# Second bias of the experts as rows in SBUF, added in a tile's last sum, and other orders of the routing steps (a vision tower layer on one core)

## The chip, the core and the metric

The kernel runs on one core of a Trainium2 chip. The metric is the device time of one execution in microseconds (us). TensorE (PE) multiplies, VectorE (DVE), ScalarE (ACT) and GpSimd (POOL) do the rest, and transfers are issued by SyncE (SP), ScalarE and GpSimd.

## The reference, cut to what matters

16 images of 36 patches give 576 tokens of D = 256. They are embedded, pass one attention block, and then 16 experts of which each token takes 4:

```python
h = h + attention(layernorm(h))
x = layernorm(h)
logits = -sum((x[:, :, None, :] - keys) ** 2, axis=-1) + einsum('bld,ed->ble', x, rw) + rb
topv, topi = top_k(logits, 4)
w = softmax(topv, axis=-1)
hidden = gelu(einsum('bld,efd->blef', x, w1) + b1)
exp_out = einsum('blef,edf->bled', hidden, w2) + b2
fused = sum(w[..., None] * take_along_axis(exp_out, topi[..., None], axis=2), axis=2)
return h + fused
```

`b2` has one row of 256 numbers for each expert. It can be added in two ways: as a product of the tokens' weights of all experts (576 x 16) with `b2` (16 x 256), or to each chosen expert's result before that is weighted.

## The kernel before

**Front part.** The 576 tokens lie in 5 row tiles of 128 (the last of 64). After the embedding, attention goes in 8 steps of two images (`B // 2`). A step `t` is on TensorE `probs_T` (L1212, transposes of the probabilities), `out_T` of the step before (L1235), `scores(t + 2)` (L1199) and `attend` (L1224, the product with the values); ScalarE copies the transposed probabilities (L689), takes the exponential of the next step's scores (`softmax_exp`, L646) and copies the transposed results (`copy_OT`, L652); VectorE scales the scores and normalizes the result (L998, L999); GpSimd subtracts the maximum (L507).

**Routing** is done for three groups of row tiles, `GROUPS = [(0, 2), (2, 3), (3, 5)]`, here groups 0, 1 and 2, between these steps. Each engine has its own order, written out by hand, with lags counted in steps from the last attention step that a group needs. In this order the parts are: `project` (PE, L1247), `residual` with the statistics (DVE, L883, L752, L755), `inverse_std` (POOL, L474, L475, into `rstd`), `normal` (DVE: `norm2` and `lbx` at L892 to L894, and the normalized rows `xa` at L758), `rows2_T` (PE, L1260), `take_hT` (ACT, L660), `logits` (PE, L1267), `choose` (DVE, L906 to L930: logits in SBUF, the 4 largest, the one-hot table `hot`, its sum `M` and the running sum `cum`), `positions` (PE, L1276, L1277), `place` (DVE, L951 to L973: each copy's slot and weight). VectorE's order for a group is `residual` at lag 1, `normal` and `choose` at lag 2, `place` at lag 3. TensorE does at a lag of 3 `positions` and at 2 `rows2_T` ahead of that step's `attend`, and `logits` behind it. ScalarE does `take_hT` at the end of a step.

**Rows go to the experts in two ways.** GpSimd scatters all 20 pieces (5 row tiles, 4 choices) of `xa`, with slot, weight and token number behind each row, to `x_sorted` in HBM (`scatter`, L345). For the first three expert tiles this would be late, so ScalarE stores the rows in `x_rows` (`store_rows`, L667) and SyncE the notes (slots, weights, token numbers) in `x_notes` (L419); `find_rows` (DVE, L936), `select` (PE, L1325) and `name_rows` (DVE, L942, L944) make the list of the rows of expert tile 0, 1 and 2, and GpSimd gathers them (`take_rows`, L533), when all of `x_rows` has landed. Between its three gathers of rows and of notes stand the last scatters.

**Expert tiles.** There are 25 tiles here of up to 128 rows of one expert. TensorE transposes a tile (`tile_T`, L1357), multiplies by `w1` (`up`, L1368), ScalarE takes the gelu (L708), TensorE multiplies by `w2` (`down`, L1381). VectorE copies the transposed rows (`take_xT`, L1015), and in `take_y` finds each row's weight (L1054, L1057) and scales the result into `ysb`, which has two places (L1060). GpSimd adds `ysb` into `out` by an indirect transfer with addition (`add_rows`, L555) and waits for its landing before the next. `take_y(i)` waits for add i-2, and stands between `take_xT(i + 1)` and `take_xT(i + 2)`. Weights (2.05 MB a tile) go through a ring of 6 slots; SyncE loads the first six tiles' in the front part (L414, L415) and each later one's when its slot is free. The first six tiles are written out, the rest is a loop with the expert read from a table `tile_ei`.

**The second bias.** VectorE makes `Wf`, each token's weight by expert (L1020, L1021); `weights_T` (PE, L1338) transposes it, ScalarE copies it to `WT` (L716, L717), `bias_rows` (PE, L1347) multiplies with `b2_sb`, VectorE adds that to `h` (L1077), and SyncE stores `h` in `out` (L422). Only then may the first add start (`out_set`).

## Time and profile before

| what | us |
|---|---|
| median of 3 runs | 313.76 (311.87, 313.76, 314.46) |
| the profiled execution | 312.15 |
| its span on the core | 310.3 |
| TensorE busy | 271.9 (88%) |
| VectorE / ScalarE / GpSimd busy | 112.5 / 91.7 / 107.3 |

A profile is of one execution; the span runs from its first to its last instruction. In the rows shown below, "space<-ps" and the like name what is written and read: `space` is one region that holds by turns the tokens, the tables of the attention and of the expert tiles (`ysb` among them), `ps` is PSUM. A row of a timeline has its start, its duration, the engine, the line, the operation, the shapes and a count; in brackets, how long the engine stood idle before and what ended that. "SPq", "ACTq" are the sequencers that issue transfers; a transfer's landing is another time.

### The profile page before, as it was taken

What the parts mean: (1) busy time and instruction counts of PE and PEld (TensorE: products, weight loads), DVE (VectorE), ACT (ScalarE), POOL (GpSimd) and SP (SyncE); (2) the same over time, 40 slices, a digit from 0 to 9 for tenths busy, and PEclk for the clock granted to TensorE, in tenths of its full rate; (3) what the DMA queues carried; (4) which work ended last, traced back from release to release, by engine and by line L of the source; (5) the groups of instructions that cost most, each with busy time, mean ns of one, the idle gap of its engine ahead of it and who ended that gap; (6) DMA issues with size and microseconds to landing.
All of it is one profiled execution on the core that took longest, in us unless ns stands there. A gap on an engine that the chain in (4) does not pass through costs nothing.

```text
span 310.3 us, 6136 instructions
## 1 busy us (share of the span) xinstructions
PE 271.9 (88%) x2042; PEld 244.8 (79%) x2042; DVE 112.5 (36%) x357; ACT 91.7 (30%) x281; POOL 107.3 (35%) x119
## 2 busy tenths in 40 slices
PE   8998889995872499999999999999999999999910
PEld 8886767784751398999999999999999998889900
DVE  4799684668476673211111211111111111121100
ACT  3005524634222032332222222333233322222200
POOL 4278834814077675421111111011111111113130
PEclk9999999999695589999999999999999999999975
DMA  7976999999999424799999799989999998872210
GB/s 248 387 203 208 282 313 302 278 321 388 393 391 393 131 87 111 168 347 380 376 361 325 242 308 305 301 241 264 256 292 332 314 293 267 272 239 22 29 20 13
DMA packets 50706, 80.71 MB, mean 260 GB/s; under 512 B 3984, under 2 KB 22688, under 8 KB 50688
## 3 DMA queue, kind: packets, MB, share of 16 engines
q1 hardware_dynamic: 45008, 73.21, 72.3%
q0 software_dynamic: 4736, 6.13, 10.4%
q10 hardware_dynamic: 944, 1.13, 1.1%
q8 instruction: 11, 0.18, 0.2%
q14 instruction: 7, 0.06, 0.1%
HBM read 62.42 MB, written 18.04 MB: 259 GB/s over the span
## 4 chain that ended last, share of the span: by engine, by line
DMA 40%; PE 33%; issue 8%; DVE 6%; POOL 4%; POOLq 2%; SPq 2%; ACT 1%; ACTq 0%; DVEq 0%
DMA out<-space 33%; PE ps L1368 10%; PE ps L1381 9%; DMA space<-in_x_tok 3%; PE ps L1153 2%; PE ps L1163 2%; DMA x_rows<-xa 2%; PE ps L1224 2%; PE ps L1199 2%; POOL x_sorted L345 2%; PE ps L1212 2%; DVE stats L752 1%; POOL rstd L475 1%; DVE kspace L834 1%; DMA space<-x_rows,who_id 1%
## 5 line engine op out<-in xcount | busy, mean ns | idle before, releaser
L555 POOL DMA_INDIRECT out<-space x25 | 38.9, 1555 | 141.1 <-DVE space L1060 78.0
L1368 PEld LDWEIGHTS ps<-space,wslots 128*128 128x128 f32 x544 | 64.5, 195 | 4.2 <-DVE space L1015 2.2
L708 ACT ACTIVATE space<-ps,wslots 128x128 f32<-128x128 f32 x136 | 38.9, 369 | 96.5 <-PE ps L1368 96.5
L1368 PE MATMUL ps<-space,wslots 128*128 128x128 f32 x544 | 65.2, 279 | 2.0 <-DVE space L1015 2.0
L1381 PE MATMUL ps<-wslots,space 128*128 128x256 f32 x272 | 61.5, 379 | 0.0
L1381 PEld LDWEIGHTS ps<-wslots,space 128*128 128x128 f32 x272 | 50.4, 190 | 6.1
L1054 DVE SCALAR_TENSOR_TENSOR eqw<-space,mine 128x4 f32<-128x4 f32 x25 | 5.5, 220 | 76.6 <-DMA out<-space 76.6
L1368 PEld LDWEIGHTS ps<-space,kspace 128*128 128x128 f32 x256 | 29.8, 192 | 1.0 <-DVE space L1015 0.7
L1368 PE MATMUL ps<-space,kspace 128*128 128x128 f32 x256 | 30.0, 275 | 0.3 <-DVE space L1015 0.3
L708 ACT ACTIVATE space<-ps,kspace 128x128 f32<-128x128 f32 x64 | 18.3, 369 | 40.2 <-PE ps L1368 40.2
L1381 PE MATMUL ps<-kspace,space 128*128 128x256 f32 x128 | 29.0, 379 | 0.0
L1381 PEld LDWEIGHTS ps<-kspace,space 128*128 128x128 f32 x128 | 23.7, 190 | 2.9
L1015 DVE COPY space<-ps 128x256 f32<-128x256 f32 x25 | 10.5, 422 | 40.9 <-PE ps L1357 40.5
L1060 DVE TENSOR_SCALAR space<-ps,wrow 128x256 f32<-128x256 f32 x25 | 12.1, 484 | 31.2 <-PE ps L1381 30.7
L345 POOL DMA_INDIRECT x_sorted<-xa,sloti x20 | 19.7, 986 | 6.0 <-issue 6.0
L474 POOL TENSOR_SCALAR rstd<-mv 128x1 f32<-128x1 f32 (+1 forms) x18 | 5.3, 293 | 28.4 <-DVE mv L755 27.9
L689 ACT COPY space<-ps 128x512 f32<-128x512 f32 x16 | 8.6, 589 | 18.5 <-PE ps L1212 18.5
L507 POOL TENSOR_TENSOR space<-space,mx 128x576 f32<-128x576 f32 x8 | 9.2, 1154 | 12.6 <-DVE mx L874 12.5
L1133 PE MATMUL ps<-kspace,space 128*128 128x256 f32 x60 | 13.2, 380 | 0.2 <-DVE kspace L806 0.2
L1133 PEld LDWEIGHTS ps<-kspace,space 128*128 128x128 f32 x60 | 11.3, 190 | 2.0 <-issue 0.5
L475 POOL TENSOR_TENSOR rstd<-rstd,half_neg 128x1 f32<-128x1 f32 (+1 forms) x18 | 10.8, 598 | 1.6 <-POOL rstd L474 0.2
L1224 PEld LDWEIGHTS ps<-Vblk,space 128*64 128x64 f32 x256 | 9.2, 149 | 2.7 <-ACT space L689 1.8
(157 smaller groups left out, 294.5 us busy)
## 6 DMA issues: line engine op xcount, KB each, us to landing
wslots<-in_w1exp SPq DMA_DIRECT2D x17, 1028.0 KB, 7.4
wslots<-in_w2exp SPq DMA_DIRECT2D x17, 1024.0 KB, 9.9
x_sorted<-blank SPq DMA_DIRECT2D x1, 10600.0 KB, 41.4
kspace<-in_w1exp SPq DMA_DIRECT2D x8, 1028.0 KB, 6.8
kspace<-in_w2exp SPq DMA_DIRECT2D x8, 1024.0 KB, 8.9
space<-x_sorted SPq DMA_DIRECT2D x22, 132.5 KB, 3.7
space<-in_x_dim SPq DMA_DIRECT2D x5, 384.0 KB, 9.1
space<-in_x_tok SPq DMA_DIRECT2D x4, 384.0 KB, 9.1
```

Of the source, the lines that this page charges most:

```text
L345: pool.indirect_dma_start(out=x_sorted[:, :], out_offset=bass.IndirectOffsetOnAxis(ap=sloti[0:rows_of(t), t, k:k + 1], axis=0), in_=xa[0:r ...
L475: G.tensor_tensor(rstd[i][:, t0:t1], rstd[i][:, t0:t1], half_neg[:, 0:t1 - t0], ALU.pow).then_inc(rstd_ready[i], t1 - t0)
L507: G.tensor_tensor(S[:, u, :, :], S[:, u, :, :], mx[:, u, :, None].broadcast_to([P, HEADS, SEQ]), ALU.subtract).then_inc(s_sub, 1)
L555: pool.indirect_dma_start(out=out[:, :], out_offset=bass.IndirectOffsetOnAxis(ap=xg[:, k, AT_TOK:ROW_W].bitcast(u32), axis=0), in_=ysb[:, ...
L689: o = A.copy(PT[:, 4 * u:4 * u + 4, :], ps[:, 3 + u, :].rearrange("p (a n) -> p a n", n=P))
L708: o = A.activation(hid[:, k % 2, fc, :], ps[:, 2 * (k % 2) + half, f * P:(f + 1) * P], ACT.Gelu, bias=wslot(k)[:, b1_at(fc):b1_at(fc) + 1])
L1015: V.tensor_copy(xgT[:, k % 2, :, :], ps[:, 4, 0:D].rearrange("p (c n) -> p c n", n=P)).then_inc(xgT_ready, 1)
L1060: V.tensor_scalar(ysb[:, k % 2, :], ps[:, 5 + k % 2, 0:D], wrow[:, k % 2:k % 2 + 1], None, ALU.mult).then_inc(y_ready, 1)
L1133: o = mm(ps[:, emb_bank(t), 0:D], xT[:, t, c, :], gW[:, c, :], start=(c == 0), stop=(c == PCH - 1))
L1224: o = mm(ps[j * SLOT:(j + 1) * SLOT, 5, a * VW:(a + 1) * VW], PT[:, a, j * SLOT:(j + 1) * SLOT], Vblk[:, 2 * t + j, a, :], start=True, sto ...
L1368: o = mm(ps[:, 2 * (k % 2) + half, f * P:(f + 1) * P], wslot(k)[:, w1_at(c, fc):w1_at(c, fc) + P], xgT[:, k % 2, c, :], start=(c == 0), st ...
L1381: o = mm(ps[:, 5 + k % 2, 0:D], hid[:, k % 2, fc, :], wslot(k)[:, W1_COLS + fc * D:W1_COLS + (fc + 1) * D], start=(fc == 0), stop=(fc == F ...
```

## The change

The lines of the kernel behind the change are some lower than before; names are the same.

1. The bias products go: no `b2_sb`, `Wf`, `WT`, `weights_T`, `bias_rows`, no addition to `h`. Instead all 16 rows of `b2` are loaded to each of the 128 partitions (`b2_rows`, 16 KB each, 2.1 MB in all), into the place of the attention's values `Vblk`, once `o_ps` says that the last attention product is done. `take_y` makes `b2w`, the row of the tile's expert times the weight, and adds it in the tile's last sum. In the loop VectorE reads the tile's expert into a register.
2. `h` is stored in `out` once `residual` is done.
3. SyncE waits ahead of tile 5's weights until all of `x_rows` has landed. The stores of the notes go from SyncE to ScalarE, behind its last work of the routing.
4. VectorE: `norm2` and `lbx` are made by `shift_logits` from the variance itself, right after `residual` (for group 2 after `place` of group 1), and `choose` stands ahead of the row norms of `normal`.
5. TensorE: `positions` comes behind the step's `attend`; the count products of `cnt_ps` come behind the three `select`.
6. ScalarE: `take_hT` comes right behind the copies of the transposed probabilities. GpSimd: one scatter instead of two of row tile 1 ahead of `rstd` of group 2.

```diff
-            sp.dma_start(b2_sb[:, :], b2).then_inc(small_in, 16)
...
+                if i == RING - 1:
+                    sp.wait_ge(rows_out, 16 * ROW_TILES)
                 sp.dma_start(w1_runs(i), w1exp[i, :, :, :].rearrange("u p n -> p u n")).then_inc(w1_in[i], 16)
                 sp.dma_start(w2_runs(i), w2exp[i, :, :, :].rearrange("u p n -> p u n")).then_inc(w2_in[i], 16)
-            for t0, t1 in GROUPS:
-                sp.wait_ge(rows_ready, t1)
-                for t in range(t0, t1):
-                    sp.dma_start(x_notes[t * P:t * P + rows_of(t), :], xa[0:rows_of(t), t, D:ROW_W]).then_inc(notes_out, 16)
             for t in range(ROW_TILES):
-                sp.wait_ge(b2_out, t + 1)
+                sp.wait_ge(pr_out, t + 1)
                 sp.dma_start(out[t * P:t * P + rows_of(t), :], h[0:rows_of(t), t, :]).then_inc(out_set, 16)
+            sp.wait_ge(o_ps, B // 2)
+            sp.dma_start(b2_rows, b2.rearrange("e n -> (e n)").partition_broadcast(P)).then_inc(b2_in, 16)
...
-            scatter(pool, 1, (0, 1))
+            scatter(pool, 1, (0,))
             inverse_std(3, *GROUPS[2])
-            scatter(pool, 1, (2, 3))
+            scatter(pool, 1, (1, 2, 3))
...
-                    if t == last_attn(t1) + 2:
-                        take_hT(t0, t1)
...
                 o.then_inc(pt_ready, 1)
+                for t0, t1 in GROUPS:
+                    if t == last_attn(t1) + 2:
+                        take_hT(t0, t1)
...
+            act.wait_ge(rows_ready, ROW_TILES)
+            for t in range(ROW_TILES):
+                act.dma_start(x_notes[t * P:t * P + rows_of(t), :], xa[0:rows_of(t), t, D:ROW_W]).then_inc(notes_out, 16)
...
+            def shift_logits(t0, t1):
                 n = t1 - t0
                 ts = slice(t0, t1)
+                dve.wait_ge(var_ready[3], t1)
+                link(V.tensor_scalar(norm2[:, ts], mv[3][:, ts, 1], EPS, None, ALU.add))
+                link(V.reciprocal(norm2[:, ts], norm2[:, ts]))
+                link(V.tensor_tensor(norm2[:, ts], norm2[:, ts], mv[3][:, ts, 1], ALU.mult))
+                V.scalar_tensor_tensor(out=lbx[:, ts, :], in0=norm2[:, ts, None].broadcast_to([P, n, E]), scalar=-float(D),
+                                       in1=lbias[:, None, :].broadcast_to([P, n, E]), op0=ALU.mult, op1=ALU.add).then_inc(lbx_ready, n)
...
-                    for lag, parts in ((3, (place,)), (2, (normal, choose)), (1, (residual,))):
+                    for lag, parts in ((3, (place,)), (2, (choose, normal)), (1, (residual, shift_logits))):
...
-            link(V.tensor_tensor(tmp4[:, :, :, :], hot[:, :, :, :], xa[:, :, AT_W:AT_SLOT, None].broadcast_to(e4), ALU.mult))
-            V.tensor_reduce(Wf[:, :, :], tmp4[:, :, :, :].rearrange("p t k e -> p t e k"), X, ALU.add).then_inc(wf_ready, 1)
...
+                V.tensor_scalar(b2w[:, k % 2, :], b2_rows[:, e], wrow[:, k % 2:k % 2 + 1], None, ALU.mult).then_inc(dve_step, 1)
+                dve.wait_ge(dve_step, steps[0] + 3 * i + 3)
                 dve.wait_ge(y_ps, i + 1)
-                V.tensor_scalar(ysb[:, k % 2, :], ps[:, 5 + k % 2, 0:D], wrow[:, k % 2:k % 2 + 1], None, ALU.mult).then_inc(y_ready, 1)
+                V.scalar_tensor_tensor(out=ysb[:, k % 2, :], in0=ps[:, 5 + k % 2, 0:D], scalar=wrow[:, k % 2:k % 2 + 1],
+                                       in1=b2w[:, k % 2, :], op0=ALU.mult, op1=ALU.add).then_inc(y_ready, 1)
...
-                    take_y(i, k, bass.ds(i, 1))
+                    e = dve.value_load(tile_ei[0:1, bass.ds(i, 1)], min_val=0, max_val=E - 1)
+                    take_y(i, k, bass.ds(i, 1), bass.ds(e * D, D))
...
-                at_lag(t, 3, positions)
                 at_lag(t, 2, rows2_T)
                 attend(t)
+                at_lag(t, 3, positions)
...
-            weights_T()
...
-                if i == 0:
-                    bias_rows()
-                if i == 1:
-                    pe.wait_ge(b2_out, ROW_TILES)
```

TensorE in attention step 6, where `positions` of group 0 is due, before (L1212 are the transposes of the probabilities, L1224 is `attend`, L1247 `project` of group 1):

```order
L1212 MATMUL ps<-const,Pr 128x128 x8
L1235 MATMUL ps<-const,O 128x128 x2
L1276 MATMUL ps<-cum,ones 128x32
L1277 MATMUL ps<-M,const 128x32
L1224 MATMUL ps<-Vblk,space 64x34 x16
L1247 MATMUL ps<-wproj_sb,space 128x256 x2
```

and the same place now:

```order
L1211 MATMUL ps<-const,Pr 128x128 x8
L1234 MATMUL ps<-const,O 128x128 x2
L1223 MATMUL ps<-vspace,space 64x34 x16
L1275 MATMUL ps<-cum,ones 128x32
L1276 MATMUL ps<-M,const 128x32
L1246 MATMUL ps<-wproj_sb,space 128x256 x2
```

The two products of `positions` moved from ahead of `attend` to behind it.

VectorE between `place` of group 1 and the choice of group 2, before:

```order
L973 CAST sloti<-xa 128x4
L892 TENSOR_TENSOR norm<-mv,rstd 128x2
L893 TENSOR_TENSOR norm<-norm,rstd 128x2
L894 SCALAR_TENSOR_TENSOR lbx<-norm,lbias 128x32
L758 TENSOR_SCALAR xa<-h,mv,rstd 128x256 x2
L906 SCALAR_TENSOR_TENSOR L<-key_sum,mv,ps 128x16 x2
```

and now:

```order
L975 CAST sloti<-xa 128x4
L888 TENSOR_SCALAR norm<-mv 128x2
L889 RECIPROCAL norm<-norm 128x2
L890 TENSOR_TENSOR norm<-norm,mv 128x2
L891 SCALAR_TENSOR_TENSOR lbx<-norm,lbias 128x32
L908 SCALAR_TENSOR_TENSOR L<-key_sum,mv,ps 128x16 x2
```

The two row norms (L758) left this place and stand now behind the last operation of the choice, and what makes `lbx` no longer reads `rstd`.

ScalarE in step 5, before (L689 copies the transposed probabilities, L646 is the next exponential, L660 is `take_hT` of group 0):

```order
L689 COPY space<-ps 128x512 x2
L646 ACTIVATE Pr<-space 128x16x36
L652 ACTIVATE space<-ps,col 128x72 x2
L660 COPY space<-ps 128x2x256
L689 COPY space<-ps 128x512 x2
```

and now:

```order
L683 COPY space<-ps 128x512 x2
L656 COPY space<-ps 128x2x256
L642 ACTIVATE Pr<-space 128x16x36
L648 ACTIVATE space<-ps,col 128x72 x2
L683 COPY space<-ps 128x512 x2
```

The copy of the transposed rows moved ahead of the exponential.

## Rows read from the trace of the kernel before

**Rows 1.** The page, chain that ended last: shares of the span by line.

```profile
DMA out<-space 33%; PE ps L1368 10%; PE ps L1381 9%; DMA space<-in_x_tok 3%; PE ps L1153 2%; PE ps L1163 2%; DMA x_rows<-xa 2%; PE ps L1224 2%; PE ps L1199 2%; POOL x_sorted L345 2%; PE ps L1212 2%; DVE stats L752 1%; POOL rstd L475 1%; DVE kspace L834 1%; DMA space<-x_rows,who_id 1%
```

**Rows 2.** Busy times of a stage: PE, PEld, DVE, ACT, POOL; clock, DMA share, GB/s.

```profile
200.00:220.00 20.00, 20.00 (x142) 18.92 (x142) 3.87 (x12) 6.87 (x24) 4.65 (x3) 1.00 0.85 258
```

**Rows 3.** Timeline of GpSimd: adds 0, 1, 5, 18 and 24 of 25.

```profile
124.85 1.66 POOL L555 DMA_INDIRECT out<-space  x1 [3.21 <-DMA out<-h]
129.00 1.58 POOL L555 DMA_INDIRECT out<-space  x1 [2.50 <-DMA out<-space]
...
158.07 1.54 POOL L555 DMA_INDIRECT out<-space  x1 [5.38 <-DMA out<-space]
...
266.66 1.55 POOL L555 DMA_INDIRECT out<-space  x1 [7.04 <-DVE space L1060]
...
300.10 1.55 POOL L555 DMA_INDIRECT out<-space  x1 [3.74 <-issue]
```

**Rows 4.** Timeline: last sums of tiles 1, 5, 24 (VectorE), two issues of SyncE.

```profile
127.31 0.48 DVE L1060 TENSOR_SCALAR space<-ps,wrow 128x256 f32<-128x256 f32 x1 [2.78 <-PE ps L1381]
...
156.29 0.48 DVE L1060 TENSOR_SCALAR space<-ps,wrow 128x256 f32<-128x256 f32 x1 [2.79 <-PE ps L1381]
...
240.23 0.35 SPq L443 DMA_DIRECT2D space<-x_sorted  x1
...
242.31 0.38 SPq L437 DMA_DIRECT2D wslots<-in_w1exp  x1
...
296.17 0.48 DVE L1060 TENSOR_SCALAR space<-ps,wrow 128x256 f32<-128x256 f32 x1 [2.11 <-PE ps L1381]
```

**Rows 5.** Timeline, attention steps 5 to 7: TensorE and ScalarE.

```profile
70.92 1.13 PE L1224 MATMUL ps<-Vblk,space 128*64 128x34 f32 x32
...
72.46 0.68 ACT L646 ACTIVATE Pr<-space 128x576 f32<-128x576 f32 x1 [2.28 <-POOL space L507]
...
75.01 1.07 PE L1212 MATMUL ps<-const,Pr 128*128 128x128 f32 x8
...
76.12 1.07 ACT L689 COPY space<-ps 128x512 f32<-128x512 f32 x2 [2.08 <-PE ps L1212]
...
79.23 1.93 PE L1224 MATMUL ps<-Vblk,space 128*64 128x34 f32 x32
...
88.52 1.97 PE L1247 MATMUL ps<-wproj_sb,space 128*128 128x256 f32 x8 [0.67 <-issue]
```

**Rows 6.** Timeline of VectorE in the last group: row norms, first and last operation of `choose`.

```profile
95.05 0.74 DVE L758 TENSOR_SCALAR xa<-h,mv,rstd 128x256 f32<-128x256 f32 x2
95.71 0.35 DVE L906 SCALAR_TENSOR_TENSOR L<-key_sum,mv,ps 128x16 f32<-128x16 f32 x2
...
98.45 0.17 DVE L930 TENSOR_TENSOR cum<-cum,M 128x16 f32<-128x16 f32 x1
```

**Rows 7.** Timeline of TensorE: `select(0)`, and the bias products of tile 0.

```profile
102.17 0.38 PE L1325 MATMUL ps<-about,space 128*128 128x2 bf16 x5
...
117.34 2.42 PE L1347 MATMUL ps<-b_sb,WT 16*128 16x256 f32 x10
```

**Rows 8.** Timeline of GpSimd: a scatter, the first gather, the last scatter.

```profile
94.62 1.07 POOL L345 DMA_INDIRECT x_sorted<-xa,sloti  x1 [0.19 <-issue]
...
103.90 0.99 POOL L533 DMA_INDIRECT space<-x_rows,who_id  x1 [1.88 <-DMA x_rows<-xa]
...
120.74 0.90 POOL L345 DMA_INDIRECT x_sorted<-xa,sloti  x1 [0.30 <-issue]
```

**Rows 9.** The chain that ended last, in order: start, duration (the second DMA is the gather).

```profile
96.18 7.14 DMA x_rows<-xa
...
103.90 2.76 DMA space<-x_rows,who_id
```

**Rows 10.** Transfers from 80 to 125 us: GB/s in 40 slices; a landing.

```profile
GB/s 387 396 408 403 383 385 387 385 389 383 400 397 405 396 419 395 384 369 350 258 191 61 62 55 123 80 157 121 4 87 68 101 4 60 60 4 97 315 211 44
...
x_sorted<-xa,sloti POOLq DMA_INDIRECT x20, 4.9
```

65 lines of the change are left out of this document (20 added, 45 removed).

## The prediction

> **What bounds the kernel now.** I read the chain that ended last first. A third of the span is the transfer "out<-space" [rows 1]: the 25 tile results that GpSimd adds into `out` one after another, each waiting for the landing of the one before. The busy times by stage show TensorE full from 200 to 220 us at 2.4 GHz [rows 2], so it looks like the bound. The starts of the adds say otherwise [rows 3]. Add 0 waited for `out<-h`; add 1 starts at 129.00, and from there each add waits for its predecessor's landing. The four steps from add 1 to add 5 take 7.3 us each. In the loop it is 8.4 (158.07 to 266.66, 13 steps), with some 1.3 us of GpSimd's own branches between a landing and the next start. TensorE is ahead: its last result is summed by 296.65 (296.17 + 0.48), and add 24 starts at 300.10 [rows 3, 4]. What shortens the kernel is what brings add 1 forward, as long as TensorE comes forward too: result 5 is ready at 156.77 [rows 4] and add 5 starts at 158.07, so the adds can gain at most 1.3 more than TensorE.
>
> **Before the first tile, attention steps 5 to 7.** TensorE stands still twice because of its order [rows 5]. (a) The logits of group 0 are ready to go when the attention product ends (70.92 + 1.13 = 72.05), but ScalarE copies their rows behind an exponential, and the transposes of step 6 (75.01) wait behind them. Now the copy stands ahead of it; the transposes wait only for the exponential (72.46 + 0.68 = 73.14) and for logits of 1.1 us, and start near 73.25: 1.75 us earlier. (b) `positions` waited for VectorE's choice, and the attention product of step 6 stood behind it (79.23), though its input was copied by 77.2 (76.12 + 1.07). Now the product goes first, at 77.2 - 1.75 = 75.45, and `positions` follows at about 76.6. That is 3.8 us less; the positions themselves and a later `place` give some back, and the last projection (88.52) moves by about 3.4. What is late next is `positions`: VectorE needs 2.9 us from the logits (95.71 to 98.62 in group 2 [rows 6]), so from 73.4 to 76.3, just in time. The four small operations of `shift_logits` (some 0.2 each, 0.8 us) stand ahead of scores that GpSimd, busy with step 6, can't take earlier anyway.
>
> **The last routing group.** VectorE did `norm2`, `lbx` and two row norms (95.05) ahead of the logits (95.71) [rows 6], after a wait for GpSimd's `rstd`. Now: variance known at 92.35 - 3.4 = 88.95; `place` of group 1 1.3; `shift_logits` 0.8; the choice starts at 91.0 instead of 95.71, 4.7 us earlier. The norms follow it, so the rows are ready at 94.6 instead of 95.8: 1.1 us earlier only. The count products (two pairs, 1.1 us) no longer stand ahead of `select(0)` at 102.17 [rows 7]: with them the first list of rows is there 4.7 + 1.1 = 5.8 us earlier, near 97.3.
>
> **The first gather.** It started at 103.90, when `x_rows<-xa` landed after 7.14 us [rows 8, 9]. This landing comes just when the backlog of weights runs out: the core moves about 390 GB/s until 102.5 us and then falls to 61 (slices of 1.1 us from 80) [rows 10]. The change holds tile 5's weights back (2.05 MB, 5.3 us at 390 GB/s) until these rows have landed, so the backlog ends near 97.5, and the rows, issued near 95.1, land at about 98. GpSimd then is the last: its first 12 scatters begin 3.5 earlier (82.2), five take 6.6, `rstd` 1.1 from 88.95, the other seven 1.27 each, and end at 99.1. First gather at 99.5: 4.4 earlier. Its landing took 2.76 on idle queues [rows 9]; now tile 5's weights, `out<-h` and 2.1 MB of bias rows are in flight. Bounds: 2.76, and 7.14 as `x_rows<-xa` had in the backlog. The nearest row is GpSimd's own indirect transfer of the same size under load, the scatter, 4.9 [rows 10]; I take it. Tile 0's rows at 104.4 instead of 106.66: 2.3 earlier, 4.4 and 0 at the bounds.
> The 7.14 us were on a queue of its own beside the weights' [rows 9]. By the Trainium skill (DMA: Bandwidth & Descriptors, Queues, rings and completion order) a DMA engine takes turns between its queues packet by packet, so a gather should hardly wait for another queue's weights. The row does not agree. By the rule TensorE would gain 2.1 us more, but the adds only 0.2, since GpSimd's scatters hold add 0 (below).
>
> **Products removed.** The bias products (117.34, 2.35 us of path) [rows 7] and the five transposes of the weights (0.55) stood in TensorE's row without a gap: 2.9 us. TensorE is 2.3 + 2.9 = 5.2 us earlier from tile 1 on.
>
> **GpSimd's side of add 1.** From the first gather (103.90) to the end of the last scatter (120.74 + 0.90) GpSimd issues without pause, 17.7 us [rows 8]. New: 99.5 + 17.7 = 117.2, plus up to 1.5 for `x_notes`, now stored by ScalarE under load (issued until 102.3, landing 3 to 5 later, wanted at 106): 1.0 taken. `out<-h` no longer waits for the bias and is long there. Add 0 starts near 118.2 instead of 124.85 and takes 4.15 as before: 122.4; result 1 is ready at 127.79 - 5.2 = 122.6. Add 1 at 122.6 instead of 129.00: 6.4 us earlier. Result 5 at 151.6 and add 5 at 151.7 fit. All later adds move by the same 6.4.
>
> **What is added in each tile.** VectorE gets `b2w`, a 128x256 multiplication in SBUF (nearest: the norms, two in 0.74 [rows 6], one alone up to 0.56), a second operand in the last sum (0 to 0.1 on 0.48) and, in the loop, a register load of the expert. SyncE has two such loads between 240.58 and 242.31 [rows 4], so at most 0.87 each. Of these 1.4 us nothing is on the path of the adds: VectorE is busy 3.87 us of 20 [rows 2], and a sum is begun when the add two before it has landed. They also delay the transpose copy behind them and so TensorE, whose last result would come at 298.0 instead of 296.65; add 24 wants it about 0.8 us ahead of 300.10. That is the cover; without it the cost would be up to 1.4 us, once. The bias rows: 4.7 MB from 98 us on (weights, `out<-h`, bias) take 12 us at 390 GB/s and land near 112, wanted at 114.5 by the first sum. At the 258 GB/s that the core moves in the stage of [rows 2] it would be 18 us, near 116, still ahead of GpSimd at 118.
> One cost may be on the path: `b2w` runs while GpSimd writes an add's descriptors (1.55 us each [rows 3]). Before, the two row norms from 95.05 ran across the scatter of 94.62, which took 1.07 instead of the 0.96 of most [rows 6, 8]. So 0 to 0.11 for each of 24 adds, 0 to 2.6; most scatters show 0.02, I take 0.5 in all.
> The Trainium skill (SBUF — State Buffer, SBUF: two separate sides) calls such a pass an exclusive lock on the ports that GpSimd needs for its descriptors, which would then wait for the whole operation. The 1.07 us does not bear that out, but it is one case; by the rule it is rival 2.
>
> **The sum.** -6.4 + 0.5 = -5.9 us: span 304.4 for 310.3, and 312.15 - 5.9 = 306.2 for the profiled execution. The three runs have a median of 313.76, 1.6 above it; a run of the new kernel should lie between what the one and the other give, 306.2 and 307.9, or a little to the upper side: I predict 307.4.
>
> **Rivals.**
> 1. The gather queues behind the weights, 7.14 us. Tile 0 starts when it does now; TensorE gains only 2.9, the adds 2.9 + 1.3 = 4.2, less 0.5: about 310. For it: 4.7 MB are put exactly where the queues were idle. Against: the weights are issued barely a us ahead of the gather. 18 in 100.
> 2. Slower: `b2w` stops GpSimd's descriptors in each add. The price is 24 x 0.44 (mean of the five norms) = 10.6 us against 6.4 gained: 310.3 + 4.2 = 314.5 of span, a time of about 317. From 0.27 us an add it eats the gain, from 0.4 the kernel is slower by 1%. For it: both start from the landing of an add and fall together. Against: the 1.07. 10 in 100.
> 3. The bias rows land late: SyncE issues them behind weights and `out<-h`, and 128 partitions read the same 16 KB. VectorE waits with the first sum, and behind it stands the copy of tile 2. Each us past 118 is lost; at 124 the gain is gone (about 313). For it: no such transfer is in the trace. 6 in 100.
>
> **How the numbers follow.** The forecast has 66 in 100, with a range of its own of 304.5 to 309.3 (gather from 2.76 to 6, descriptors 0 to 2.6, the runs' own spread of 2.6). A measurement tells about 1% from no change, 3.1 us. Faster by over 1% is below 310.6: nearly all of the forecast (0.64), 0.11 of rival 1, 0.02 of rival 3: 0.77. Within 1%: the rest of rival 1, half of 3, a part of 2, 0.15. Slower 0.08. The range 304.0 to 312.0 leaves out most of rival 2, part of 3 and a larger gain than I see.
>
> **What would show it.** Right: the attention product of step 6 near 75.5, the last projection near 85, the first gather near 99.5 behind GpSimd's scatters and not behind `x_rows<-xa`, no products between the tiles, add 0 near 118, add 1 near 122.6, and from there the same steps of 7.3 and 8.4. Wrong: adds in the loop longer than 1.55 us on GpSimd or further apart than 8.4, a gather of 7 us, VectorE waiting for the bias rows, or TensorE's last result later than the landing of add 23.

## The result: 0.8% faster, against 2% forecast

| | before | changed |
|---|---|---|
| median of 20 runs (us) | 313.81 | 311.76 |
| ratio, with its 95% interval | | 0.9919 (0.989 to 0.9948) |
| the profiled execution | 312.15 | 309.71 |
| its span | 310.3 | 307.8 |
| forecast (range) | | 307.4 (304.0 to 312.0) |

The changed kernel is faster, by 2.1 us of median and 2.5 us by the ratio and the spans, where the forecast wanted some 6. Its median lies inside the range, at the upper end. A median here is over all runs, while a ratio compares only those runs of each kernel that lie within 1.5% of its fastest, so the two can differ by up to 0.9%.

**TensorE before the first tile.** The timeline of TensorE in the changed kernel (L1223 is `attend`, L1246 `project`, L1320 `select(0)`, L1338 the first transposes of a tile, L1349 `up`, L1362 `down`):

```profile
74.68 1.13 PE L1223 MATMUL ps<-vspace,space 128*64 128x34 f32 x32 [0.94 <-ACT space L683]
...
82.50 1.75 PE L1246 MATMUL ps<-wproj_sb,space 128*128 128x256 f32 x7 [0.67 <-issue]
...
93.89 0.36 PE L1320 MATMUL ps<-about,space 128*128 128x2 bf16 x5 [1.28 <-DVE space L938]
...
106.15 0.69 PE L1338 MATMUL ps<-const,space 128*128 128x128 f32 x2 [7.45 <-DMA space<-x_rows,who_id]
107.45 5.41 PE L1349 MATMUL ps<-space,wslots 128*128 128x128 f32 x32 [0.61 <-DVE space L1018]
112.70 0.38 PE L1338 MATMUL ps<-const,space 128*128 128x128 f32 x2
...
119.94 0.38 PE L1338 MATMUL ps<-const,space 128*128 128x128 f32 x2
```

The attention product of step 6 starts at 74.68 for 79.23 and the last projection at 82.50 for 88.52 [rows 5]: 6.0 us earlier. `select(0)` is 8.3 earlier [rows 7]. Then TensorE waits 7.45 us for the first gather and starts tile 0 at 106.15; before, the gather landed at 106.66 [rows 9], 0.5 us later. The list of rows came early and the rows themselves did not.

**GpSimd and the loads around it.** The timeline of GpSimd in the changed kernel (L345 scatters, L529 gathers, L551 adds):

```profile
94.89 1.45 POOL L345 DMA_INDIRECT x_sorted<-xa,sloti  x1 [0.30 <-DVE who_id L946]
...
98.54 0.99 POOL L529 DMA_INDIRECT space<-x_rows,who_id  x1 [0.51 <-DMA x_rows<-xa]
...
108.91 0.98 POOL L529 DMA_INDIRECT space<-x_notes,who_id  x1 [4.27 <-DMA x_notes<-xa]
...
118.96 0.90 POOL L345 DMA_INDIRECT x_sorted<-xa,sloti  x1 [0.30 <-issue]
120.16 1.66 POOL L551 DMA_INDIRECT out<-space  x1 [0.30 <-issue]
125.14 1.58 POOL L551 DMA_INDIRECT out<-space  x1 [3.32 <-DMA out<-space]
...
155.22 1.54 POOL L551 DMA_INDIRECT out<-space  x1 [5.62 <-DMA out<-space]
...
264.23 1.56 POOL L551 DMA_INDIRECT out<-space  x1 [7.01 <-issue]
...
297.55 1.55 POOL L551 DMA_INDIRECT out<-space  x1 [3.77 <-issue]
```

The issues of ScalarE and SyncE meanwhile:

```profile
97.78 3.28 ACTq L702 DMA_DIRECT2D x_notes<-xa  x5
...
98.29 0.37 SPq L412 DMA_DIRECT2D kspace<-in_w1exp  x1
...
99.31 3.88 SPq L416 DMA_DIRECT2D out<-h  x5
103.24 0.61 SPq L418 DMA_DIRECT2D vspace<-in_b  x1
```

Its transfers from 80 to 125 us (KB each, us to landing):

```profile
vspace<-in_b SPq DMA_DIRECT2D x1, 2048.0 KB, 13.6
...
x_notes<-xa ACTq DMA_DIRECT2D x1, 2.2 KB, 9.0
```

and the chain of waits that ended last:

```profile
92.50 5.78 DMA x_rows<-xa
98.28 0.26 issue
98.54 7.57 DMA space<-x_rows,who_id
```

The first gather starts 5.4 us earlier than in [rows 8], and lands after 7.57 us instead of 2.76 [rows 9]. Of the 5.4, 4.8 are gone there. A third thing stands in its place on GpSimd: a wait of 4.27 us for `x_notes`. So add 0 starts 4.7 earlier and add 1 3.9 earlier than in [rows 3]. Add 24 is 2.55 earlier, which is the difference of the two spans.

### The profile page after: what moved, and what is told of

Same layout as the page of the kernel before. It is cut to its first block, busy times and chain, and to the rows that moved or that the text cites. A ratio compares the mean times of both kernels' runs of the same rounds, so it can differ in the third digit from the quotient of the medians.

```text
span 307.8 us, 6247 instructions
## 1 busy us (share of the span) xinstructions
PE 267.0 (87%) x2027; PEld 240.6 (78%) x2027; DVE 118.3 (38%) x379; ACT 91.4 (30%) x279; POOL 108.2 (35%) x119
## 4 chain that ended last, share of the span: by engine, by line
DMA 45%; PE 30%; issue 9%; DVE 8%; POOLq 2%; POOL 1%; ACT 1%; SPq 1%; ACTq 0%; DVEq 0%
DMA out<-space 38%; PE ps L1349 8%; PE ps L1362 7%; DMA space<-in_x_tok 3%; DMA space<-x_rows,who_id 2%; PE ps L1198 2%; PE ps L1152 2%; PE ps L1162 2%; PE ps L1223 2%; PE ps L1211 2%; DMA x_rows<-xa 2%; DVE stats L748 2%; PE ps L1246 1%; DVE kspace L830 1%; PE ps L1234 1%
## 5 line engine op out<-in xcount | busy, mean ns | idle before, releaser
L551 POOL DMA_INDIRECT out<-space x25 | 38.9, 1558 | 140.3 <-issue 113.1
L1349 PEld LDWEIGHTS ps<-space,wslots 128*128 128x128 f32 x544 | 64.6, 196 | 6.2 <-DVE space L1018 4.6
L1349 PE MATMUL ps<-space,wslots 128*128 128x128 f32 x544 | 65.6, 280 | 3.6 <-DVE space L1018 3.6
L1362 PE MATMUL ps<-wslots,space 128*128 128x256 f32 x272 | 61.5, 379 | 0.0
L1362 PEld LDWEIGHTS ps<-wslots,space 128*128 128x128 f32 x272 | 50.4, 190 | 6.1
L1349 PEld LDWEIGHTS ps<-space,kspace 128*128 128x128 f32 x256 | 29.8, 192 | 1.3 <-DVE space L1018 0.9
L1349 PE MATMUL ps<-space,kspace 128*128 128x128 f32 x256 | 30.0, 275 | 0.5 <-DVE space L1018 0.5
L1362 PE MATMUL ps<-kspace,space 128*128 128x256 f32 x128 | 29.0, 379 | 0.0
L1362 PEld LDWEIGHTS ps<-kspace,space 128*128 128x128 f32 x128 | 23.7, 190 | 2.9
L345 POOL DMA_INDIRECT x_sorted<-xa,sloti x20 | 20.5, 1024 | 6.0 <-issue 5.7
L1060 DVE SCALAR_TENSOR_TENSOR space<-ps,wrow,b2w 128x256 f32<-128x256 f32 x25 | 12.1, 484 | 19.0 <-PE ps L1362 18.5
L1338 PE MATMUL ps<-const,space 128*128 128x128 f32 x50 | 9.8, 280 | 7.4 <-DMA space<-x_rows,who_id 7.4
L683 ACT COPY space<-ps 128x512 f32<-128x512 f32 x16 | 8.6, 589 | 13.6 <-PE ps L1211 13.6
L1338 PEld LDWEIGHTS ps<-const,space 128*128 128x128 f32 x50 | 6.3, 145 | 7.6 <-DMA space<-x_rows,who_id 7.6
## 6 DMA issues: line engine op xcount, KB each, us to landing
vspace<-in_b SPq DMA_DIRECT2D x1, 2048.0 KB, 13.6
```

Source lines behind the costliest of these rows:

```text
L345: pool.indirect_dma_start(out=x_sorted[:, :], out_offset=bass.IndirectOffsetOnAxis(ap=sloti[0:rows_of(t), t, k:k + 1], axis=0), in_=xa[0:r ...
L551: pool.indirect_dma_start(out=out[:, :], out_offset=bass.IndirectOffsetOnAxis(ap=xg[:, k, AT_TOK:ROW_W].bitcast(u32), axis=0), in_=ysb[:, ...
L683: o = A.copy(PT[:, 4 * u:4 * u + 4, :], ps[:, 3 + u, :].rearrange("p (a n) -> p a n", n=P))
L1060: V.scalar_tensor_tensor(out=ysb[:, k % 2, :], in0=ps[:, 5 + k % 2, 0:D], scalar=wrow[:, k % 2:k % 2 + 1], in1=b2w[:, k % 2, :], op0=ALU.m ...
L1338: o = tr(ps[:, 4, c * P:(c + 1) * P], xg[:, k, c * P:(c + 1) * P], ident)
L1349: o = mm(ps[:, 2 * (k % 2) + half, f * P:(f + 1) * P], wslot(k)[:, w1_at(c, fc):w1_at(c, fc) + P], xgT[:, k % 2, c, :], start=(c == 0), st ...
```

## The experiments

Times are compared with the kernel before on the same chip in the same session; e1 to e4, e5 to e8, e9 to e12 and e13 to e16 are a session each. "Steps" is add 1 to add 24. It is 171.1 us before and 172.4 in the changed kernel.

**e1: hold the stream back.** SyncE sends the bias rows, `out<-h` and tile 5's weights only once the three gathers have landed. The notes stay.

```diff
+            for i in range(FIRST):
+                sp.wait_ge(found_in[i], 16)
             sp.wait_ge(o_ps, B // 2)
             sp.dma_start(b2_rows, ...)
...
+            for i in (RING - 1,):
+                sp.dma_start(w1_runs(i), ...)
```

> Edit: SyncE issues the bias rows, the stores of h and tile 5's weights (4.7 MB, in this order) only when the three gathers have landed. Stream theory (these bytes are what the first gather waits for, 7.6 us from 98.54 to 106.15): the gather lands in about 3 us, tile 0 starts near 102, 5 us earlier; the notes land before 105, so GpSimd's wait of 4.3 us goes, the last scatter ends near 116 instead of 119.9, and add 1 starts near 120.5 instead of 125.1. Time 4 to 5 us below the changed kernel, ratio to before 0.975 to 0.98. Rivals (small note pieces, or GpSimd's own last scatters ahead of the gather): the gather still takes 6 us or more, time as the changed kernel, 0.99.

Measured: 311.31, ratio 0.9883 (0.983 to 0.9935). The gather still takes 6.0 us. The timelines of TensorE and GpSimd:

```profile
104.98 0.69 PE L1341 MATMUL ps<-const,space 128*128 128x128 f32 x2 [6.21 <-DMA space<-x_rows,who_id]
...
105.45 0.97 POOL L532 DMA_INDIRECT space<-x_notes,who_id  x1 [0.38 <-DMA x_notes<-xa]
...
119.18 1.66 POOL L554 DMA_INDIRECT out<-space  x1 [2.65 <-DMA out<-h]
125.67 1.58 POOL L554 DMA_INDIRECT out<-space  x1 [4.83 <-DMA out<-space]
```

The wait for the notes falls from 4.27 to 0.38 us, so the stream was what made them late. But what was held back now comes under add 0: `out<-h` is late, add 0's own landing takes 6.5 us, and add 1 is where it was.

**e2: hold the notes back.** ScalarE stores the notes once the gathers have landed. The stream stays.

```diff
             act.wait_ge(rows_ready, ROW_TILES)
+            for i in range(FIRST):
+                act.wait_ge(found_in[i], 16)
             for t in range(ROW_TILES):
                 act.dma_start(x_notes[...], ...)
```

> Edit: ScalarE stores the notes (five stores of 36-byte rows, issued 97.8 to 101) only after the three gathers have landed. Small-pieces theory (between 98 and 102 us the queues are busy at 0.7 to 0.8 but move only 110 to 127 GB/s): the gather lands 3 us sooner, near 103, and TensorE starts earlier; the notes are later, though, so GpSimd waits for them until about 109 to 112 and add 1 does not gain. Stream theory: the gather lands at 105 to 106 as in the changed kernel, the notes at 112 or later, and the kernel is 2 to 4 us slower than the changed one.

Measured: 321.92, ratio 1.0213 (1.0149 to 1.0278). The gather takes 6.0 us here as well, and the notes, stored at 108.18 beside 4.7 MB, hold GpSimd up:

```profile
105.28 0.69 PE L1340 MATMUL ps<-const,space 128*128 128x128 f32 x2 [6.57 <-DMA space<-x_rows,who_id]
...
119.00 0.97 POOL L529 DMA_INDIRECT space<-x_notes,who_id  x1 [13.69 <-DMA x_notes<-xa]
...
130.22 1.66 POOL L551 DMA_INDIRECT out<-space  x1 [0.30 <-issue]
```

Neither load alone explains the 7.6 us. Either of them is enough for 6.

**e3: the old orders.** The new bias part and SyncE's new order stay, and the orders of edits 4 to 6 of the change are undone: `normal` ahead of `choose`, `positions` ahead of `attend`, the count products ahead of `select`, `take_hT` last, two scatters ahead of `rstd`. `shift_logits` stays, right ahead of `normal`.

```diff
+            normal(*GROUPS[2])
             choose(*GROUPS[2])
-            normal(*GROUPS[2])
...
+                at_lag(t, 3, positions)
                 at_lag(t, 2, rows2_T)
                 attend(t)
-                at_lag(t, 3, positions)
```

> Edit: the bias rows and SyncE's new order stay, but the orders of the routing on TensorE, VectorE, ScalarE and GpSimd go back. My reading is that the new orders bring all of the gain up to the gather (5.4 us) and the removed products 2.9 us, of which the queues took back most. Then this kernel has the gather's start back at 104 to 105 and its long landing, tile 0 near 112 instead of 107.5, less of nothing behind it, and is slower than before: ratio 1.00 to 1.015. Rival (the orders were given back anyway, only the products count): time as the changed kernel, 0.99.

Measured: 322.87, ratio 1.027 (1.0226 to 1.0315). The timeline of GpSimd:

```profile
105.39 0.99 POOL L529 DMA_INDIRECT space<-x_rows,who_id  x1 [2.14 <-DVE who_id L945]
...
121.12 0.97 POOL L529 DMA_INDIRECT space<-x_notes,who_id  x1 [9.46 <-DMA x_notes<-xa]
...
132.34 1.66 POOL L551 DMA_INDIRECT out<-space  x1 [0.30 <-issue]
```

Without the early list of rows, the notes are stored behind the stream (at 107.56, and it sets out from 101.66 on) and meet all of it, and the bias part costs 2.7%. The orders are what makes the change pay.

**e4: the second bias left out of the sums.** No `b2w`, no second operand, no register load of the expert; the output lacks the second bias.

```diff
-                V.tensor_scalar(b2w[:, k % 2, :], b2_rows[:, e], wrow[...], None, ALU.mult)
...
+                V.tensor_scalar(ysb[:, k % 2, :], ps[:, 5 + k % 2, 0:D], wrow[...], None, ALU.mult)
```

> Left out: the second bias (b2w, its addition and the register load in the loop); its rows are still loaded. Loop theory (the steps of the adds from 1 to 24 took 172.4 instead of 171.1 us because b2w runs against the descriptors of the adds and delays VectorE): add 24 stands 171.1 or less behind add 1, time 1.3 us below the changed kernel or more. Rival (the difference is the scatter of single steps, 0.5 to 1 us each): the same time within 0.3%.

Measured: 312.84, ratio 0.9866 (0.9829 to 0.9904). Its profile is of a long execution (314.56), so the 173.4 us of its steps decide nothing. The ratio is 0.5% below the changed kernel's 0.9919 (0.989 to 0.9948), but the intervals overlap: open here, and taken up again in e11.

**e5: the changed kernel again**, on another chip.

> The changed kernel, unaltered, as the measure for this call: ratio to before 0.985 to 0.995, first gather near 98.5 landing 6 to 7.6 us later.

Measured: 313.61, ratio 0.9949 (0.9879 to 1.0019). The profiled execution took 316.22, so its rows are not compared here.

**e6: quiet gathers.** e1 and e2 together (`out<-h` ahead of the bias rows), and GpSimd does its last eight scatters ahead of the three gathers of notes.

```diff
-            scatter(pool, 3, (0, 1))
+            scatter(pool, 3)
+            scatter(pool, 4)
             pool.wait_ge(notes_out, 16 * ROW_TILES)
-            take_rows(0, x_notes, slice(D, ROW_W), notes_in[0])
-            scatter(pool, 3, (2, 3))
...
+            for i in range(FIRST):
+                take_rows(i, x_notes, slice(D, ROW_W), notes_in[i])
```

> Edit: the stores of the notes and then the stores of h, the bias rows and tile 5's weights wait for the three gathers; GpSimd does its eight last scatters first and gathers the notes behind them. Either one alone (bytes held back, notes held back) left the gather at 6.0 us. Two-causes theory (the small note pieces and the stream each slow it, one is enough): the gather lands in about 3 us, tile 0 starts at 103 instead of 107.5, the last scatter does not wait and add 0 starts near 116; 4 us or more below the changed kernel, ratio to before 0.975 to 0.98. Queue theory (the gather stands behind GpSimd's own last scatters): it still takes 6 us; tile 0 near 106, but add 0 near 116 to 117, so 1 to 3 us below the changed kernel.

Measured: 307.29, ratio 0.9883 (0.9837 to 0.993), the lowest median of its session.

```profile
98.83 0.99 POOL L532 DMA_INDIRECT space<-x_rows,who_id  x1 [0.58 <-DMA x_rows<-xa]
...
101.65 0.69 PE L1340 MATMUL ps<-const,space 128*128 128x128 f32 x2 [2.72 <-DMA space<-x_rows,who_id]
...
109.28 0.38 PE L1340 MATMUL ps<-const,space 128*128 128x128 f32 x2
...
119.05 0.22 DVE L1054 SCALAR_TENSOR_TENSOR eqw<-space,mine 128x4 f32<-128x4 f32 x1 [8.85 <-DMA space<-x_notes,who_id]
...
121.21 1.73 POOL L551 DMA_INDIRECT out<-space  x1 [5.07 <-DVE space L1062]
125.79 1.60 POOL L551 DMA_INDIRECT out<-space  x1 [2.85 <-DMA out<-space]
```

The gather is there after 2.8 us, as before the change, and tile 0 starts 4.5 us earlier than in the changed kernel. Tile 1 starts 3.4 earlier (109.28 for 112.70). GpSimd is through at 116.14 (115.20 + 0.94), yet add 0 waits 5.07 us: the first sum lacks the notes. Add 1 is no earlier than in the changed kernel. I took the bias rows for the cause. But they were issued at 106.71 and took 11.1 us, so they were there at 117.8, ahead of the notes, and e14 says the same. The gather of rows is not always 2.8 with the same quiet: up to the first product of TensorE it is 2.8 in e10, 2.9 in e14, 3.2 in e13, 3.7 in e11 and 4.2 in e9, and stays below the 6.0 of e1 and e2 in all.

**e7: do GpSimd's own scatters delay the gather?** The four scatters of row tile 2 go behind the gathers of rows.

```diff
             scatter(pool, 1, (1, 2, 3))
-            scatter(pool, 2)
...
+            scatter(pool, 2)
             scatter(pool, 3, (0, 1))
```

> Edit: the four scatters of row tile 2 stand behind the three gathers instead of ahead of them; notes and SyncE's stream as in the changed kernel. Queue theory: with GpSimd's queue empty the gather lands in 3 to 4 us, TensorE starts tile 0 near 103. Stream and small-pieces theories: 6 to 7.6 us as before, TensorE starts near 107. In either case add 0 is some 4 us later, since the four scatters are not hidden any more.

Measured: 310.91 in one run. GpSimd stood idle 6.08 us ahead of the gather, so its queue had nothing fresh in it, and the gather took from 98.20 to 104.20 all the same: 6.0. In e6 all scatters stood ahead of it, and it took 2.8. So its own scatters don't explain what it takes beyond 2.8; whether they add the last 1.6 under load, one run can't say (the changed kernel itself shows 7.1 to 7.8).

**e8: the orders alone.** The kernel before with edits 4 to 6, and the bias products, the notes on SyncE and the weights as they were. The edit is that of e3 the other way round, with `shift_logits` added.

> The kernel before with the new orders of the routing on TensorE, VectorE, ScalarE and GpSimd, and nothing else. The attention steps should gain their 6 us (last projection near 82.5), but tile 5's weights stay ahead of the stored rows, which should land when the backlog runs out, near 102.5, so the first gather starts near 103 (103.9 before), on quieter queues: tile 0 gains 1 us, the scatters end 4 us earlier. Ratio 0.99 to 1.00: the orders alone bring little. Rival (the orders are the whole gain and the bias part brings none): 0.985 or less.

Measured: 309.82, ratio 0.9931 (0.989 to 0.9972). The timelines of GpSimd and TensorE:

```profile
100.14 0.99 POOL L533 DMA_INDIRECT space<-x_rows,who_id  x1 [2.78 <-DMA x_rows<-xa]
...
116.16 2.42 PE L1353 MATMUL ps<-b_sb,WT 16*128 16x256 f32 x10
...
123.15 1.66 POOL L555 DMA_INDIRECT out<-space  x1 [5.49 <-DMA out<-h]
```

The orders alone reach the ratio of the whole change. Here add 0 waits for the products, at 123.15; the changed kernel does without them and starts it at 120.16. The stored rows, expected near 102.5, were there at 99.88: issued at 93.45, they took 6.43 us (7.12 in e16). In the changed kernel, which holds tile 5's weights back for them, they take 5.78 (6.21 and 6.38 in e12 and e15). So by these profiles the holding back buys less than a us.

**e9 and e11: e6 with the weights last, with and without the bias in the sums.** In e9 tile 5's weights also wait for the bias rows; e11 is e9 with e4's edit, so its output lacks the second bias.

```diff
+            sp.wait_ge(b2_in, 16)
             for i in (RING - 1,):
                 sp.dma_start(w1_runs(i), ...)
```

> Edit: as the kernel with quiet gathers, and tile 5's weights wait until the bias rows have landed. There add 0 waited until 121.21 for the first sum, which waited for the bias rows, sent together with the weights. Theory: the bias rows land near 112, add 0 starts when GpSimd is through with its scatters and notes, near 116.3, add 1 near 121 instead of 125.8; 4 to 5 us below the kernel with quiet gathers, ratio to before 0.965 to 0.975. Rival (the landing of the bias rows is set by themselves, 16 KB read 128 times): add 0 stays near 120, time within 1 us of that kernel.

> Left out: the second bias in the sums (b2w, its addition, the register load), on the kernel with quiet gathers and tile 5's weights last. Loop theory (b2w costs the adds something, up to 1.3 us in all): 1 us or more below that kernel. Rival (VectorE's addition is hidden): the same within 0.3%.

Measured: e9 312.15, 0.9935 (0.9896 to 0.9973); e11 312.7, 0.986 (0.9795 to 0.9925). The bias rows, issued at 106.86 with little beside them, let the weights go at 118.06 only: 11.2 us for 2 MB. The weights then fall on add 0, whose landing stretches from 4.6 us in e6 to 7.9. Add 0 starts at 121.08 as in e6, not at 116.3: the first sum waits here too for the gather of notes, which takes 6.1 us from 112.84 with the bias rows in flight. The steps are 170.3 in both, so making `b2w` in each tile costs the adds nothing that shows there. The ratio without it is 0.75% lower, as e4's was 0.5% lower; but both pairs of intervals overlap, and the medians of e9 and e11 are the other way round, so a cost of that size is neither shown nor excluded.

**e10: quiet gathers, with the bias products.** e8 with e6's holding back.

> The kernel before with the new orders and the same quiet gathers (tile 5's weights and all notes behind them, GpSimd's scatters ahead of the notes), but the bias still as products. If the bias rows are worth what I took (2.9 us of TensorE, h stored early): gather 2.8 us, tile 0 at 102 to 103, the products end near 112, h is stored near 117, add 0 near 119 to 120, add 1 near 124, so 2 to 3 us above the kernel with the bias rows and tile 5's weights last; ratio 0.975 to 0.985. Rival (the bias part is worth nothing): the same time as that kernel.

Measured: 313.06, 0.9936 (0.989 to 0.9982). In its profile the front part ran late (first gather at 102.19), so that its adds say little; the ratio is e8's, and e9's as well.

**e12, e15: the changed kernel twice more; e13: e6 again; e16: e8 again.**

> The changed kernel, unaltered, beside the others of this call: ratio 0.99 to 0.995. Its medians and those of the kernel with only the new orders (0.9931) would be the same, which says that the bias part and SyncE's new order together brought nothing beyond the orders.

> The kernel of e6_quiet_gathers again. Theory (the load around the three gathers costs the changed kernel its gain): 1 to 2% faster than the changed kernel on the same chip and a ratio near 0.985 to before; the first gather lands in under 3 us, add 1 near 126. Rival (the time follows the front part and the pace of the loop, and a quiet gather does not reach the end, since add 0 waits for the bias rows instead): both versions within 0.5% of one another, ratio near 0.992.

> The changed kernel once more, for the comparison with e13 and e14 on this chip: ratio to before 0.990 to 0.995, first gather 6 to 8 us long, add 1 near 125 to 128.

> The kernel of e8_orders_only again. If the bias part brings nothing beyond the orders: within 0.5% of the changed kernel. If it does bring its 2.9 us of products: 1% above the changed kernel.

| us | median | ratio, interval | first gather, long | add 0 | add 1 | add 24 |
|---|---|---|---|---|---|---|
| e12 changed | 311.68 | 0.99 (0.984 to 0.996) | 101.03, 7.8 | 122.10 | 127.78 | 298.65 |
| e15 changed | 310.8 | 0.989 (0.9836 to 0.9944) | 100.57, 7.1 | 121.09 | 127.08 | 298.21 |
| e13 quiet | 309.62 | 0.9845 (0.9793 to 0.9897) | 101.36, 3.2 | 124.05 | 128.84 | 297.70 |
| e16 orders | 312.16 | 0.9893 (0.9846 to 0.994) | 101.60, 6.0 | 126.30 | 130.55 | 299.23 |

Three of the four are of one session (e12 is not). The front part comes out 2 to 3 us apart from profile to profile, so a single pair of profiles does not settle the last us. e13's rival came nearer than its theory: it and e15 are 0.5% apart. Of its 3.2 us, 0.4 are the issue (1.37 for 0.99; see rival 2 below).

**e14: the bias rows early.** e6, with the bias rows loaded in the place of tile 4's weights, and the weights of tiles 4 and 5 behind the gathers.

```diff
+            sp.wait_ge(s_ps, B)
+            sp.wait_ge(o_ps, B // 2)
+            sp.dma_start(b2_rows, ...).then_inc(b2_in, 16)
             for i in range(FIRST):
                 sp.wait_ge(found_in[i], 16)
...
-            for i in (RING - 1,):
+            for i in (RING - 2, RING - 1):
```

> Quiet gathers, and the bias rows loaded in the place of tile 4's weights in SyncE's row (tile 4's and 5's behind the gathers). Theory (in e6 only the bias rows' late landing at 120 held add 0): the first sum waits for TensorE alone, add 0 near 117.5 and add 1 near 122 instead of 121.2 and 125.8, the whole 2 to 4 us below e13. Rival (add 0's landing is long under the weights that now follow, as 7.9 us in e9, and the loop's pace takes back the rest): add 0 earlier, but add 1 not before 125 and the time as e13.

Measured: 311.48, ratio 0.992 (0.9888 to 0.9952). The timelines of GpSimd and VectorE:

```profile
114.64 0.98 POOL L531 DMA_INDIRECT space<-x_notes,who_id  x1 [0.30 <-issue]
...
120.52 0.22 DVE L1053 SCALAR_TENSOR_TENSOR eqw<-space,mine 128x4 f32<-128x4 f32 x1 [8.07 <-DMA space<-x_notes,who_id]
...
122.68 1.73 POOL L550 DMA_INDIRECT out<-space  x1 [4.55 <-DVE space L1061]
130.61 1.60 POOL L550 DMA_INDIRECT out<-space  x1 [6.20 <-DMA out<-space]
```

The bias rows were issued at 80.38 and took 18.7 us, so they are long there, and the first sum still waits, for the gather of notes: 5.9 us from 114.64, under the weights. My reading of e6 fell with this. Beside weights (here) or beside the bias rows (e9) the gather of notes takes about 6 us, as the gather of rows did. Add 0's landing (7.9 us) is the rival's, and the median is no lower than e13's: the quiet was bought where the list of rows is gathered and paid back at the notes and at add 0.

## Why the prediction was right in direction and too large

**Right.** The chain of adds bounds the kernel, and the end moves with add 1, give or take the steps (below). The attention steps came out better than worked out: 3.4 us at the last projection was forecast, 6.0 measured. `attend` of step 6 is 0.8 earlier than the 75.45 forecast, and what `positions` was to give back behind it did not come. The first gather, wanted at 99.5, starts at 98.54. The products leave TensorE as priced: from tile 0 to tile 2 it takes 13.8 us (106.15 to 119.94), and 16.7 before by the same row (106.71 to 123.36), 2.9 less.

**Luck.** `x_rows` lands at 98.28, forecast 98, but not for the reason given. The last rows were to be issued near 95.1 and to land some 3 us later, on queues that the held-back weights had left. They were issued at 92.50, because the front part gained more than forecast, and took 5.78; e8, with nothing held back, took 6.43. Two errors cancel. And the first gather stands behind `x_rows<-xa` (idle 0.51 us here, 2.56 and 2.73 in e12 and e15), where the prediction wanted it behind GpSimd's scatters.

**Wrong: two terms of the sum, under one load.** The step that failed is "Add 1 at 122.6 instead of 129.00: 6.4 us earlier"; measured are 3.9. Two of its terms are behind that. First, "`x_notes`, now stored by ScalarE under load ...: 1.0 taken". The wait is 4.27 us. From the start of the first gather to the end of the last scatter GpSimd needs 21.3 us (98.54 to 119.86) where 18.7 were forecast. e1 takes the stream away and the wait is 0.38: shown. Second, the gather's landing, "4.9; I take it", is 7.57, beyond even the upper bound of 7.14 that rival 1 had. e6 takes both loads away and it is 2.8: shown. Its size follows no sum: notes alone 6.0 (e1), stream alone 6.0 (e2), both 7.6. The landing of add 0 was taken at 4.15 "as before" and is 4.98. A gather of 7 us and a VectorE that waits for the bias rows were among the prediction's own signs of being wrong, and both came.
Add 1, forecast at 122.6, came at 125.14. Worked out: the gather 1.0 earlier, GpSimd's stretch 2.6 longer, 0.3 more to add 0, 0.6 more from add 0 to add 1 (4.98 for the 4.4 from 118.2 to 122.6), together 2.5. In the profiles of e12 and e15 it was instead the sum of tile 1 that add 1 waited for (4.03 and 4.33 us), so there the late gather holds the end as well; the two sides stand within a us of each other.

**The rest, 1.3 us in the steps, is not shown to belong to the change.** The sum had 0.5 for them, for `b2w` against GpSimd's descriptors; that term measured 0.1 (25 adds of 1558 ns for 1555), so the steps are 0.8 longer than the sum had them. This and the 2.5 at add 1 are all but 0.1 of what the span missed (307.8 for 304.4). The median is 2.05 above the profiled execution where the forecast had allowed 1.2. The steps are 172.4 in this profile, 170.9 and 171.1 in e12 and e15, and 171.1 before; over the kernels that were tried they go from 167.3 (e6) to 174.0 (e2). Where in the chain such a us goes could not be tied to anything. One thing the rows do show: a step is 7.3 to 8.4 us while weights are loaded, and 5.1 from add 20 on (277.09 to 297.55, four steps), where the page has the core move 27 GB/s or less. So the landing of an add is one more small transfer that takes longer beside a stream, and that may be where the steps get their length; no run tests it.

**TensorE's gain is not passed on.** At tile 2 it is 3.4 us ahead of before (119.94 for 123.36), at the last sum 1.0. The timelines of VectorE and TensorE of the changed kernel, late in the loop:

```profile
255.19 0.22 DVE L1052 SCALAR_TENSOR_TENSOR eqw<-space,mine 128x4 f32<-128x4 f32 x1 [6.58 <-DMA out<-space]
256.15 0.48 DVE L1060 SCALAR_TENSOR_TENSOR space<-ps,wrow,b2w 128x256 f32<-128x256 f32 x1
256.55 0.41 DVE L1018 COPY space<-ps 128x256 f32<-128x256 f32 x1
...
257.02 3.84 PE L1349 MATMUL ps<-space,wslots 128*128 128x128 f32 x32 [0.84 <-DVE space L1018]
...
295.19 0.48 DVE L1060 SCALAR_TENSOR_TENSOR space<-ps,wrow,b2w 128x256 f32<-128x256 f32 x1 [2.50 <-PE ps L1362]
```

A tile takes TensorE 7.24 us (112.70 to 119.94) and an add 8.4 in the loop (155.22 to 264.23, 13 steps). So the sum waits for the add two before it, the copy behind the sum waits with it, and TensorE waits 0.5 to 0.93 us in five tiles. A TensorE that is further ahead only waits from an earlier tile on. The products' 2.9 us were never worth more to the end than what they brought forward at add 0. And not even that is left at the end. The orders alone (e8, e16) have add 1 at 127.39 and 130.55, the changed kernel at 125.14, 127.78 and 127.08, in the mean 2.3 us earlier; but their steps are 168.1 and 168.7 us and its 172.4, 170.9 and 171.1. So add 24 is no earlier with the bias part than without it. What takes the 2.3 us back in the steps is open.

**The rivals.** Rival 1 (the gather queues) is what happened, with 7.6 us for 7.14. It had the adds gain 4.2 us (3.9 measured) and a time of about 310 (median 311.76). That it comes so near is in part luck: it was priced on TensorE's side, and missed that the notes queue in the same way and hold GpSimd up. Rival 2 (`b2w` stops GpSimd's descriptors) has no part in the time. The page's costliest groups, of the changed kernel:

```profile
L551 POOL DMA_INDIRECT out<-space x25 | 38.9, 1558 | 140.3 <-issue 113.1
```

An add takes GpSimd 1558 ns; it took 1.55 us in [rows 3], and 0.44 more was the rival's price. But the mechanism is real, for other passes. VectorE's `find_rows` has two inputs in SBUF; the timeline of VectorE has it beside the scatter of 94.89 shown above:

```profile
94.69 0.82 DVE L938 TENSOR_TENSOR space<-places,place_of 128x640 bf16<-128x640 f32 x1
```

The scatter starts 0.62 us before this pass ends and takes 1.45 us, where most take 0.96; the next one, 0.55 before the end of the next such pass, takes 1.39: 0.49 and 0.43 longer. The same pair of lengths stands in e1, e2, e6, e9, e11 and e14, and a gather of rows that starts in such a pass takes 1.37 (e13). The `b2w` passes are short (353 ns), and most adds start ahead of them; the first adds of e6, e9, e13 and e14, which start in one with 0.20 us left, take 1.73 instead of 1.66. So it is its length and its place that make `b2w` cheap. The prediction's sign, 1.07 us beside two row norms, was no such case: the pause before that scatter was 0.19 instead of 0.30, the sum of both is as always 1.26, and the same 1.07 stands at 88.41 in the changed kernel with no norms beside it. The Trainium skill (SBUF — State Buffer, SBUF: two separate sides) has a pass of VectorE in a two-port mode, or with two inputs in SBUF, lock GpSimd out. The scatters beside `find_rows` agree with the second; for `b2w`, which has one such input, the rows show 0.07 us at most.

Rival 3 (the bias rows land late) is half seen: 13.6 us to landing, and the first sum waits for them. VectorE's timeline:

```profile
116.94 0.22 DVE L1052 SCALAR_TENSOR_TENSOR eqw<-space,mine 128x4 f32<-128x4 f32 x1 [3.33 <-DMA vspace<-in_b]
```

But GpSimd is busy until 119.86, which hides it. In e15 it comes through: GpSimd is done at 119.20 and add 0 waits for the first sum until 121.09. In e14 the bias rows come early and nothing is gained.

**Against a rule.** The gather goes through GpSimd's queue, the weights and notes through others, and still it takes 2.8, 6.0 or 7.6 us, by what else is in flight. The Trainium skill (DMA: Bandwidth & Descriptors, Queues, rings and completion order) has the engines take turns by packet, from which the prediction concluded that it would hardly wait; the rows speak against that conclusion. The same section says that a transfer is reported done only after the earlier writes of its DMA engine, on all its queues. The rows agree with that (e1, e2, e6), but no run tells it from plain queueing.

**What the change consists of.** The orders alone have ratios of 0.9931 and 0.9893, the changed kernel 0.9919, 0.9949, 0.99 and 0.989. The bias rows with SyncE's new order add nothing that shows, and with the old orders they cost 2.7% (e3). With quiet gathers on top, the kernel is the lowest of its session in e6 and e13 (0.9883 and 0.9845; the changed kernel beside it 0.9949 and 0.989). By these ratios that is 0.7% and 0.5% less than the changed kernel; the intervals overlap, so I call it likely and not shown.

## What to carry to other kernels

When work is removed so that a small transfer on the path can start earlier, look at what else starts at that moment. Here weights, `out<-h`, bias rows and 36-byte notes all set out between 97.8 and 103.2 us, around one gather, and the small transfers with someone waiting paid for it. Quiet is moved and not made: what is held back over one wait falls on the next, so hold it only to where nobody waits. And time won on an engine that is ahead of the bounding chain ends as a wait somewhere later, so price it by what it brings forward there.
